# Adding four partition groups of attention sums with a 32-column summing matrix on TensorE

## What was changed

The matrix `summing`, 128x32, holds a one where the row's number modulo 32 is the column's. It is built once from the identity. The fold multiplies each 128x128 tile of `o_part`, transposed, by it, in place of a transpose by the identity, so that PSUM holds the four groups already added, 4 x 32 columns. VectorE's sum over the groups and its buffer `sums` go; the reciprocal and the scaling read PSUM, the scaling comes one half step earlier, and it is the scaling that releases the bank. The turn, the later transpose of `o_tok`, has no wait of its own for the heads, since its wait for the bank covers it.

```diff
-    sums = sb("sums", [P, QT, NAS_DIM + 1], F32)
+    summing = sb("summing", [P, VW], F32)
...
+    folded = misc[:, 0:QT * VW].rearrange("p (t w) -> p t w", w=VW)
...
             for t in range(QT):
-                last = pe.transpose(misc[:, t * P:(t + 1) * P], o_part[:, i, t * P:(t + 1) * P], ident[:, :])
+                last = pe.matmul(folded[:, t, :], o_part[:, i, t * P:(t + 1) * P], summing[:, :], start=True, stop=True)
             last.then_inc(S["misc_full"], 1)
 
-        def turn(units, job):
-            pe.wait_ge(S["heads_normed"], units)
+        def turn(job):
             start_job(job)
...
         dve.wait_ge(S["const_in"], 16)
+        link(dve.tensor_reduce(summing[:, :], ident[:, :].rearrange("p (g w) -> p w g", w=VW), AX.X, ALU.add))
...
-        def fold_sum(kind, u, job):
-
-            d = dims[kind]
+        def fold_recip(kind, job):
+
             dve.wait_ge(S["misc_full"], job + 1)
-            need(dve, S["heads_normed"], u)
-            dve.tensor_reduce(sums[:, :, 0:d + 1], misc.rearrange("p (t g w) -> p t w g", t=QT, w=VW)[:, :, 0:d + 1, :],
-                              AX.X, ALU.add).then_inc(S["misc_free"], 1)
-
-        def fold_recip(kind, u, job):
-            dve.wait_ge(S["misc_free"], job + 1)
-            dve.reciprocal(recip[:, 0:QT], sums[:, :, dims[kind]]).then_inc(S["heads_recip"], 1)
+            dve.reciprocal(recip[:, 0:QT], folded[:, :, dims[kind]]).then_inc(S["heads_recip"], 1)
 
         def fold_scale(kind, u, h):
 
             d = dims[kind]
             dve.wait_ge(S["heads_recip"], u + 1)
-            dve.tensor_tensor(o_tok[:, :, h * d:(h + 1) * d], sums[:, :, 0:d],
+            dve.tensor_tensor(o_tok[:, :, h * d:(h + 1) * d], folded[:, :, 0:d],
                               recip[:, 0:QT].unsqueeze(2).to_broadcast([P, QT, d]), ALU.mult) \
-                .then_inc(S["heads_normed"], 1)
+                .then_inc(S["misc_free"], 1)
...
                             if name == "fold":
-                                fold_sum(kind, u0 + hj - 1, job)
+                                fold_recip(kind, job)
...
                             name, hj, sj = x.job_before(h, s, k, 1)
-                            if name == "fold":
-                                fold_recip(kind, u0 + hj - 1, x.job(b, hj, sj))
-                            name, hj, sj = x.job_before(h, s, k, 2)
                             if name == "fold":
                                 fold_scale(kind, u0 + hj - 1, (hj - 1) % heads)
```

More of the change, by code:

```diff
@@ L376, in build_program @@
         misc_full misc_free high_ready mid_ready rest_ready parts_ready parts_sent
-        heads_recip heads_normed rot_sum_done
+        heads_recip rot_sum_done
         q_weights_in node_weights_in nas_k_in nas_qa_in nas_qb_in rot_k_in rot_qa_in rot_qb_in
@@ L1097, in _ @@
                     if name == "turn":
-                        turn(u0, job)
+                        turn(job)
                     if name == "out":
@@ L1570, in _ @@
                     if name == "fold":
-                        fold_sum(kind, u0 - 1, job)
-                        fold_recip(kind, u0 - 1, job)
+                        fold_recip(kind, job)
                         fold_scale(kind, u0 - 1, heads_of[kind] - 1)
```

## The program it belongs to

```python
def _mha(q, k, v, wq, wk, wv, wo):
    qh = (q @ wq).reshape(B, S, H, dh)
    kh = (k @ wk).reshape(B, S, H, dh)
    vh = (v @ wv).reshape(B, S, H, dh)
    scores = jnp.einsum('bqhd,bkhd->bhqk', qh, kh) / jnp.sqrt(jnp.asarray(dh, q.dtype))
    attn = jax.nn.softmax(scores, axis=-1)
    ctx = jnp.einsum('bhqk,bkhd->bqhd', attn, vh).reshape(B, S, d)
    return ctx @ wo
...
for c in range(NUM_NOD):
    ...
    o = _mha(q, k, v, Wq[c], Wk[c], Wv[c], Wo[c])
    nodes[c] = act_w[c] * o + q
```

## Where the time went without the edit

| | value |
|---|---|
| time of the kernel, median of 3 | 4025.66 us |
| span of the profiled execution | 4021.3 us |
| PE, busy | 3607.0 us, 90% of the span |
| DVE (VectorE), busy | 3109.9 us, 77% |
| ACT (ScalarE), busy | 2717.4 us, 68% |
| DVE sum of the fold, 256 times | 103.8 us, 405 ns each |
| chain that ended last | PE 85%, issue 6%, DVE 5%, DMA 2% |

### One profiled run, no edit

How to read it: one execution, slowest core, us unless ns; L and a number is a source line. 1 busy time by engine, 2 the same in 40 slices (tenths; PEclk the granted TensorE clock), 3 DMA queues, 4 the chain that set the end, 5 groups by cost and what they waited for, 6 DMA issues and landing times.

```text
span 4021.3 us, 70032 instructions
## 1 busy us (share of the span) xinstructions
PE 3607.0 (90%) x20832; PEld 1289.2 (32%) x20832; DVE 3109.9 (77%) x6100; ACT 2717.4 (68%) x4993; POOL 354.7 (9%) x1338
## 2 busy tenths in 40 slices
PE   2097799999999999999999999999963999999996
PEld 1054233333333333333333333333321333333334
DVE  5045688878888888888888888888864888888874
ACT  3043477777777777777777777777750777777772
POOL 2031000000000000000000000000010000000000
PEclk7556799999999999999999999999985999999997
DMA  3400411101111111111111111000013000000000
GB/s 63 55 1 20 68 26 22 21 17 26 26 25 27 23 25 25 25 29 26 26 25 29 26 22 25 10 14 14 14 32 55 9 5 9 5 9 5 5 1 11
DMA packets 107418, 90.78 MB, mean 23 GB/s; under 512 B 25816, under 2 KB 101600, under 8 KB 106880
## 3 DMA queue, kind: packets, MB, share of 16 engines
q1 hardware_dynamic: 107136, 87.49, 10.7%
HBM read 60.19 MB, written 26.21 MB: 21 GB/s over the span
## 4 chain that ended last, share of the span: by engine, by line
PE 85%; issue 6%; DVE 5%; DMA 2%; ACT 1%; POOL 1%; SPq 0%; DVEq 0%; ACTq 0%; POOLq 0%
PE ps L1144 25%; PE ps L1132 24%; PE ps L1041 22%; PE ps L1010 3%; PE ps L998 3%; PE ps L1030 2%; DVE row_max L1433 1%; DMA parts_k<-big 1%; DMA kst<-parts_k 1%; PE ps L948 1%; PE ps L939 1%; PE ps L920 1%; PE ps L929 1%; POOL kst L603 1%; DVE stats L1278 1%
## 5 line engine op out<-in xcount | busy, mean ns | idle before, releaser
L1433 DVE TENSOR_REDUCE row_max<-ps 128x1 f32<-128x512 f32 x4096 | 2629.6, 682 | 509.5 <-PE ps L1041 494.0
L829 ACT ACTIVATE big<-ps 128x512 f32<-128x512 f32 x4096 | 2219.0, 601 | 715.3 <-PE ps L1144 688.3
L1041 PE MATMUL ps<-kst,big 96*128 96x512 bf16 (+1 forms) x4096 | 1568.3, 384 | 97.5 <-DMA kst<-parts_k 78.9
L1144 PE MATMUL ps<-big,kst 99*128 99x512 bf16 x4096 | 1568.9, 384 | 19.3 <-ACT big L829 14.1
L1132 PE MATMUL ps<-big,vst 128*32 128x512 f32 x8192 | 1094.2, 606 | 2.2 <-ACT big L829 1.8
L1144 PEld LDWEIGHTS ps<-big,kst 99*128 99x128 bf16 x4096 | 398.6, 97 | 1229.6 <-ACT big L829 881.8
L1041 PEld LDWEIGHTS ps<-kst,big 96*128 96x128 bf16 x4096 | 401.6, 98 | 488.5 <-DVE row_max L1433 118.3
L608 POOL TENSOR_TENSOR max_parts<-neg_max,zeros 128x4 bf16<-128x4 f32 x320 | 66.7, 208 | 3133.6 <-DVE neg_max L1438 2881.2
L1132 PEld LDWEIGHTS ps<-big,vst 128*32 128x32 f32 x8192 | 161.4, 108 | 416.0 <-ACT big L829 329.3
L736 ACT ACTIVATE big<-ps 3x512 bf16<-3x512 f32 x256 | 151.1, 590 | 114.6 <-PE ps L1030 108.2
L1367 DVE TENSOR_REDUCE neg_max<-ps 128x4 f32<-128x512 f32 x64 | 44.0, 691 | 191.9 <-PE ps L920 191.9
(11 more groups left out here) (167 smaller groups left out, 1617.1 us busy)
## 6 DMA issues: line engine op xcount, KB each, us to landing
big<-parts_q SPq DMA_DIRECT2D x336, 64.0 KB, 2.3
kst<-parts_k SPq DMA_DIRECT2D x120, 128.0 KB, 4.6
parts_q<-parts SPq DMA_DIRECT2D x26, 384.0 KB, 2.5
parts_k<-parts SPq DMA_DIRECT2D x20, 384.0 KB, 2.5
kst<-parts_k SPq DMA_DIRECT2D x24, 256.0 KB, 8.7
parts_k<-big SPq DMA_DIRECT2D x10, 384.0 KB, 2.5
kst<-parts_k SPq DMA_DIRECT2D x6, 512.0 KB
big<-parts_q SPq DMA_DIRECT2D x6, 512.0 KB
```

What stands on the lines that cost most here:

```text
L829: act.activation(probs[:, i % 8, :], ps[:, BANK[i], :], ACT.Exp, scale=float(dims[kind]) ** -0.5).then_inc(S["exp_done"], 1)
L1041: pe.matmul(ps[:, MAXES + BANK[i], :], qst[0:M_ROW, q0:q0 + P], keys, start=True, stop=True) \
L1144: pe.matmul(ps[:, BANK[i], :], kst[0:K_ROWS, key0:key0 + P], qst[0:K_ROWS, h * BLK:(h + 1) * BLK], start=True, stop=True).then_inc(S["st_r ...
L1433: dve.tensor_reduce(row_max[:, par, at:at + 1], ps[:, MAXES + BANK[i], :], AX.X, ALU.max) \
```

## Expected

TensorE was taken to set the pace where the change acts. 4025.7 us before, plus 113 for eight f32 weight loads replacing four, less 5 for shorter row-maxima waits, gave about 4133 us; range 4100 to 4170.

## Measured

The kernel now needs 2.4% more time.

The changed kernel takes 4121.97 us, the median of 4 runs (4118.08 to 4127.44), against 4025.91 us for the kernel before, run beside it: a ratio of 1.0242, 95% interval 1.0228 to 1.0257. It is slower, by 96 us.

What follows compares the result with a forecast made beforehand.

Steps and rivals of the forecast that it cites:

- each unit's extra time is paid almost one to one: Attention units, 700 to 2500 us: TensorE matmuls fill 1779.67 of 1800 us, so stream changes show almost one to one.
- the instruction count doubles: Fold on TensorE: a transpose is one instruction, an f32 matmul two, so eight f32 weight loads replace four.
- the weight loads pace the eight: Fold on TensorE: the load, not the 32 moving columns, paces each instruction, at about 0.11 us.
- the gate matmuls near the end: Nearest row for the price: 128x128 f32 load, 40 moving columns, 32 in 7.05 us, 0.220 each at clock 0.50.
- VectorE's saving: The removed sum, 103.8 us in all, lies off the path; fewer short waits for row maxima, perhaps 5 us.
- The late release of the bank: PSUM bank released after the scaling; its next user comes two steps later, so no wait expected.
- the price of the eight instructions: Fold on TensorE: eight take about 0.88 us, 0.44 more than the transposes; 113 us over 256 units.
- the short operand buys nothing: Fold: shortening the moving operand from 128 to 32 columns gains nothing, since the load paces each matmul.
- The 0.11: Estimated us per f32 fold matmul at full clock, the same as a transpose with 128 columns.
- The way to the other side: Rival in the fold: loads hide, moving columns set the pace; 0.22 us, 56 us less, 3969 us; faster by over 0.2%: 0.07.

## Review

### Why the prediction was right

**The main cause.** TensorE sets the pace and is full (1783.00 of 1800 us in the middle of the changed kernel), and the change makes its stream longer. A transpose of a 128x128 f32 tile is one instruction with one weight load. An f32 matmul of the same tile is two instructions with two loads, so the fold went from four instructions to eight. The fold's hold on the stream, which is how much later the next matmul starts than it would without the fold, is 0.81 us in place of 0.44 us: 256 x 0.37 = 95 us of the 96 measured. With only the transposes turned into matmuls by the same identity, and VectorE's sum left in, the kernel took 118 us more than before. With only VectorE's side changed and the transposes kept (it then takes one of the four groups, and their sum is left out), it took 4023.28 against 4025.36 us.

**The chain of reasons.** The prediction said that in a full TensorE stream each unit's extra time is paid almost one to one. It is: over seven variants the fold's extra hold times 256 gave the measured difference within 7 us. It said that the instruction count doubles, read from the x8 of an f32 projection beside the x4 of the fold. The trace after has x2048 for x1024. It said that the weight loads pace the eight. With 96 of the 128 columns loaded (a quarter of the tokens left out) the steps from one matmul's start to the next shrank from 0.112 to 0.085 us and the kernel took 4068.39 us, while streaming 64 columns in place of 32 left it at 4122.96 us. The row that the prediction rested on, the gate matmuls near the end, could not by itself tell a weight load from a fixed cost of each instruction; the kernel with 96 columns could, since a fixed cost would have left it at 4122 us.

The Trainium skill, "TensorE: Matmul & The Clock Gate", section "LDWEIGHTS (loading the stationary operand)", puts a load at its columns divided by 1.2, in nanoseconds, whatever the rows. The steps from matmul to matmul that the loads pace here, at a granted clock of 1.00, are 0.112, 0.085 and 0.058 us for 128, 96 and 64 columns, each 5 ns above its 107, 80 and 53 ns. The section "Weight-path perf modes — Fast Weight Load (FWL) and DoubleRow" of the same page has a faster load for operands of 128 columns that are not FP32, and with the operand in bf16 the steps fell to between 0.025 and 0.028 us; no run here shows that this is the reason.

**VectorE's saving.** The prediction gave the removed sum, 103.8 us of busy time, a value of about 5 us. With VectorE's side changed alone the kernel took 2 us less, with an interval from 6 less to 2 more, so this term could not be told from nothing. In that kernel VectorE was busy for 73 us less, and its idle time before the row maxima grew by 74 us, from 509.5 to 583.5: time freed on an engine that already waits becomes waiting. In the changed kernel it is 658.8 us, but not all of that is freed time. With only the transposes turned into matmuls, which frees nothing on VectorE, it grew as well, to 592.4 us, since the kernel is longer.

**The late release of the bank.** No wait was expected from it, since the bank's next user comes two steps later. The kernel with VectorE's side changed alone, which keeps the late release, shows none: between 700 and 2500 us TensorE waited for VectorE for 4.0 us in all before, and for 2.4 us in that kernel and in the changed one.

**What was off.** The forecast was 4133 us and the time 4122. The mis-sized term is the price of the eight instructions: 0.88 us was forecast, 0.11 each, and they hold the stream for 0.81 us, so that the term is 95 and not 113 us. Seven of the eight steps from one start to the next are 0.108 to 0.112 us, as forecast. The first is 0.032 us. The load of the first matmul had begun 0.22 us before it, under the matmul of the row maxima that precedes the fold, so that the first step seems left to the 32 streamed columns, though this reason was not tried by itself. With 64 and 128 streamed columns this step was 0.058 and 0.112 us, and the other seven did not change. So "the short operand buys nothing" holds for seven steps and fails for one: with 128 streamed columns and VectorE's sum kept the hold was 0.89 us and the kernel took 4143.46 us, so that the short operand, with what VectorE saved, bought 21 us of the 118 that the doubled instructions had cost.

The 0.11 itself came out so close with some luck. The prediction divided the 7.05 us of 32 gate matmuls, which had run at a granted clock of 0.50, by 32 and halved the result. The 7.05 us include the tail of the last matmul; nearly all of the starts are 0.213 to 0.214 us apart, and half of that is 0.107. At a granted clock of 1.00 the steps were 0.112, so that the two small errors nearly cancel.

**The way to the other side.** The prediction's strongest rival was a gain of 56 us, if the loads hid behind the matmuls and the streamed columns set the pace. With f32 the loads didn't hide in seven of the eight steps. With the fold's operands in bf16, at the price of the lower bits of the sums, the fold held the stream for 0.10 us and the kernel took 3943.46 against 4023.35 us. So it is the f32 operand that turned the change into a loss. How much bf16 transposes alone, with VectorE's sum kept, would have gained was not measured.

### What to carry to other kernels

Before a transpose is replaced by a matmul that "does more", count the instructions and weight loads of each in the trace. In f32 a transpose of a tile was one of each and a matmul two, and a narrow moving operand saves little when a wide f32 tile has to be loaded for it. Where TensorE is full, read how long a job holds its stream from the starts of the matmuls around it, not from busy times: that hold times the count gave every time of this study to within 7 us. Work taken off an engine that is waiting anyway is not a credit to set against it.

### What the runs showed of the hardware that was not expected

- With 64 output columns the records show the form 128*64, and the weight load no longer starts under the matmul before it: it began 0.31 us after that matmul's start instead of at once, and the load after the fold began 0.15 us after the last fold matmul's start, also instead of at once. With 96 columns (form 128*96) the load began at once. Loading 96 columns was therefore faster than loading 64: 4068.39 against 4090.24 us. The same 0.31 us stands between a max tile and the load of the value products, whose form is 128*32, in every trace of this case. That the form is the reason was not tried by itself.
- With 128 f32 columns loaded, the fold took 0.81, 0.84 and 0.89 us for 32, 64 and 128 streamed columns. The whole difference is in the first of its eight steps, 0.032, 0.058 and 0.112 us, whose load had begun under the matmul before it; the other seven took 0.108 to 0.112 us each in all three. In the time of the kernel, 32 and 64 columns could not be told apart (4121.97 and 4122.96 us).
- Four bf16 loads of 128 columns with 32 streamed followed each other at 0.025 to 0.028 us, while a single such load is recorded as 97 ns and an f32 one, at a step of 0.112 us, as 192 ns: the mean of one load is not its price in a stream.
